# Two mixture-of-experts layers computed over gathered tiles of the chosen tokens instead of over all tokens

### Which function is being tuned?

```python
def _L2_ffn_ref(x, gate_w, gate_b, w1, b1, w2, b2):      # hidden 512
    raw_weights = jax.nn.softmax(flat_x @ gate_w + gate_b, axis=-1)
    top_w, top_idx = jax.lax.top_k(raw_weights, 2)
    gate_output = (jax.nn.one_hot(top_idx, 8) * top_w[..., None]).sum(axis=-2)
    h = jax.nn.gelu(jnp.einsum('td,edh->teh', flat_x, w1) + b1, approximate=False)
    expert_out = jnp.einsum('teh,ehd->ted', h, w2) + b2
    return jnp.einsum('ted,te->td', expert_out, gate_output)

def _L3_ffn_ref(x, router_w, w1, w2, w3):                 # hidden 256
    probs = jax.nn.softmax(x @ router_w, axis=-1)
    routing_weights, selected_experts = jax.lax.top_k(probs, 2)
    routing_weights = routing_weights / routing_weights.sum(axis=-1, keepdims=True)
    combine = zeros((T, 8)).at[arange(T)[:, None], selected_experts].add(routing_weights)
    h = silu(einsum('td,edf->tef', x, w1)) * einsum('td,edf->tef', x, w3) * combine[:, :, None]
    return einsum('tef,efd->td', h, w2)

t = t + _L2_ffn_ref(_ln_t(t), ...)
t = t + _L3_attn_ref(_ln_t(t), ...)
t = t + _L3_ffn_ref(_ln_t(t), ...)
```

### What was edited?

For each layer the kernel now finds each token's two experts, ranks the (token, expert) pairs by expert and gives every pair a slot. The slots of each expert are padded to whole tiles of 128, `NT` = 39 tiles in all. The list of the rows of each slot is built by products of one-hot matrices. GpSimd gathers each tile's normalised rows from DRAM (`xs_d`) with an indirect transfer and scatters each tile's results to DRAM (`ys_d`) with another. TensorE reads the tile's expert number into a register and takes that expert's weights, all of which lie split in on-chip memory (`wHL2`, `wHL3`). Afterwards the two result rows of each token are fetched; ScalarE scales the rows of the second choice, VectorE the rows of the first, and both are added to `t`. The weights of the first layer are loaded and split during the first attention (ScalarE high, GpSimd low), and those of the second during the first layer's tiles.

```diff
+TM = P
+NT = (TOPK * T + E * (TM - 1)) // TM
+NXG, NX, NYO = 6, 4, 3
+        def high2(act, experts):
+            for e in experts:
+                act.wait_ge(s_raw2[e // (E // 2)], 16)
+                act.activation(wHL2[:, e, 0, :], wraw2[:, e, 1, :], ACT.Copy).then_inc(s_h2, 1)
+        def low2(pool, experts):
+                pool.tensor_tensor(wHL2[:, e, 1, :], wraw2[:, e, 1, :], wHL2[:, e, 0, :].bitcast(F32), ALU.subtract)...
...
             products(0)
+            low2(pool, (0, 1))
             weights(0)
             products(1)
+            low2(pool, (2, 3))
             weights(1)
             ln_pool(pool, 1, 0)
+            low2(pool, range(4, E))
...   sync: the rows of every choice out to DRAM, and the results back
+                            sp.dma_start(by_place(xs_d, k, s), xc[:, s]).then_inc(z["xst"], 16)
+                for n in range(NYO):
+                    sp.wait_ge(st[n], st0[n] + 16 * len(range(n, NT, NYO)))
+                for c in range(NCH if layer == 1 else 2):
+                    fetch(sp, c)
...   gpsimd
+                def gather(j):
+                    if j >= NXG:
+                        pool.wait_ge(z["xt"], z0["xt"] + j - NXG + 1)
+                    pool.indirect_dma_start(xg[:, j % NXG, :], None, xs_d[:],
+                                            bass.IndirectOffsetOnAxis(idx[:, j:j + 1], 0)).then_inc(ld[j % NXG], 16)
+                def scatter(j):
+                    pool.wait_ge(z["yo"], z0["yo"] + j + 1)
+                    pool.indirect_dma_start(ys_d[:], bass.IndirectOffsetOnAxis(idy[:, j:j + 1], 0),
+                                            yo[:, j % NYO, :], None).then_inc(st[j % NYO], 16)
+                for j in range(NXG + 2):
+                    gather(j)
+                for j in range(NT):
+                    scatter(j)
+                    if j + NXG + 2 < NT:
+                        gather(j + NXG + 2)
...   scalar, tile by tile
+                    act.activation(xa[:, j % NX, :], ps[:, XB + j % 2, 0:P], ACT.Copy)...                      # high
+                    act.activation(hraw[:, j % 2, :], ps[:, HB + j % 2, 0:hid], ACT.Gelu if layer == 0 else ACT.Silu)...
+                    act.activation(hH[:, j % 2, :], ps[:, HTB + j % 2, 0:hid], ACT.Copy)...                    # hidden_high
...   tensor
+                def ranks(g):
+                    pe.matmul(o[:, lo:end], trib[:], maskb[:, lo:end, :], start=True, stop=False)
+                    for r in range(end - 1):
+                        x = pe.matmul(o[:, end - n:end], onesPb[:], maskb[:, r:r + 1, :].to_broadcast([P, n, E]), ...)
+                for q in range(CHK):
+                    for i in range(q * R * TOPK // CHK, (q + 1) * R * TOPK // CHK):
+                        x = pe.matmul(ps[:, MB, 0:2 * NT], lanes[:, i, :], rowno[:, i].rearrange("p a n -> p (a n)"), ...)
+                def tile_expert(j):
+                    return pe.value_load(ej[0:1, j:j + 1], min_val=0, max_val=E - 1)
+                def transposed(j):
+                    pe.transpose(ps[:, XB + j % 2, 0:P], xg[:, j % NXG, :], ident).then_inc(z["xt"], 1)
+                def up(j):
+                    e = tile_expert(j)
+                    if layer == 0:
+                        pe.matmul(o, oh[:, j:j + 1].to_broadcast([P, P]), biases[:, 0:up_cols], start=True, stop=False)
+                    pe.matmul(o, xa[:, j % NX, :], wh, start=layer == 1, stop=False)
+                    pe.matmul(o, xb[:, j % NX, :], wh, start=False, stop=False)
+                    pe.matmul(o, xa[:, j % NX, :], wl, start=False, stop=True).then_inc(z["up"], 1)
+                def hidden_transposed(j):
+                    for h in range(hc):
+                        x = pe.transpose(ps[:, HTB + j % 2, h * P:(h + 1) * P], hraw[:, j % 2, h * P:(h + 1) * P], ident)
+                def down(j):
+                    e = tile_expert(j)
+                    for h in range(hc):
+                        pe.matmul(o.rearrange("p (i n) -> p i n", i=2), hH[:, j % 2, h * P:(h + 1) * P], both, ...)
+                        if layer == 0 and h == 0:
+                            pe.matmul(o[:, 0:P], oh[:, j:j + 1].to_broadcast([P, P]), biases[:, F2:F2 + P], ...)
+                        x = pe.matmul(o[:, 0:P], hL[:, j % 2, h * P:(h + 1) * P], wHL[:, bass.ds(e, 1), 0, cols]..., ...)
+                for p in range(NT + 2):
+                    if p < NT:
+                        up(p)
+                    if 1 <= p < NT + 1:
+                        hidden_transposed(p - 1)
+                    if p + 2 < NT:
+                        transposed(p + 2)
+                    if p >= 2:
+                        down(p - 2)
...   vector: routing, then tile by tile low, (multiplied), hidden_low, result; at the end combine
+                centred(0)
+                masked(0)
+                centred(1)
+                masked(1)
+                starts()
+                slots()
+                rows_of_slots()
+                tables()
+                places_aside()
+                gates()
+                    for q in range(CHK):      # in slots()
+                        dve.tensor_tensor(lanes[:, some], lane_of[:, some, None].to_broadcast([P, RK // CHK, P]),
+                                          iotab[:][:, None].to_broadcast([P, RK // CHK, P]), ALU.is_equal)...
+                def result(j):
+                    dve.tensor_reduce(yo[:, j % NYO, :], o.rearrange("p (i n) -> p n i", i=2), AX.X, ALU.add)...
+        def weighted_rows(act, layer, c):
+                    x = act.activation(y_rows(1, s, b), y_rows(1, s, b), ACT.Copy, scale=gk[:, row(layer, s, b), 1:2])
+        def combine(dve, layer, c):
+                    x = dve.scalar_tensor_tensor(t[:, s, b, :], y_rows(0, s, b), gk[:, row(layer, s, b), 0:1], t[:, s, b, :], ALU.mult, ALU.add)
+            chv.done(dve.tensor_tensor(t[...], t[...], lnT[:, :, 2 * c * P:(2 * c + 2) * P], ALU.add))
```

More of the change, by code:

```diff
@@ L585, in weighted_there, with _ @@
                 engine.wait_ge(m2["wd"], s * (B - len(WPOOLS[0])) + len([x for x in range(q) if x not in WPOOLS[s]]) + 1)
+        @block2.sync
+        def _(sp):
+            for half in range(2):
+                e = slice(half * E // 2, (half + 1) * E // 2)
+                sp.dma_start(wraw2[:, e, 1, :], a["ex2"][e].rearrange("e p n -> p e n")).then_inc(s_raw2[half], 16)
+        def high2(act, experts):
[3 more added lines that the diff above has]
+        def low2(pool, experts):
+            for e in experts:
+                pool.wait_ge(s_h2, e + 1)
+                pool.tensor_tensor(wHL2[:, e, 1, :], wraw2[:, e, 1, :], wHL2[:, e, 0, :].bitcast(F32), ALU.subtract).then_inc(s_l2, 1)
         @block2.gpsimd
@@ L658, in _ @@
             values(1)
+            high2(act, range(4, E))
             sums(0)
@@ L899, in place, with y_rows, by_place @@
[L899 to L911, removed]
+        def y_rows(k, s, b):
+            return xc[:, s, b, :] if k == 0 else lnT[:, s, b * P:(b + 1) * P]
+        def by_place(dram, k, s):
+            return dram[1 + k * T + s * BLK:1 + k * T + (s + 1) * BLK].rearrange("(b p) c -> p b c", b=B)
@@ new lines, in fetch @@
+        def fetch(sp, c):
+            for b in (2 * c, 2 * c + 1):
+                sp.dma_start(both[:].rearrange("p (k b c) -> p k b c", k=TOPK * S, b=B)[:, :, b],
+                             ys_d[1:1 + TOPK * T].rearrange("(k b p) c -> b p k c", k=TOPK * S, b=B)[b]).then_inc(gathered[c], 16)
+        def weighted_rows(act, layer, c):
+            act.wait_ge(gathered[c], (layer + 1) * 16 * 2)
+            for b in (2 * c, 2 * c + 1):
+                for s in range(S):
+                    x = act.activation(y_rows(1, s, b), y_rows(1, s, b), ACT.Copy, scale=gk[:, row(layer, s, b), 1:2])
+            x.then_inc(y_weighted, 1)
@@ new lines, in combine @@
+        def combine(dve, layer, c):
+            dve.wait_ge(gathered[c], (layer + 1) * 16 * 2)
+            for b in (2 * c, 2 * c + 1):
+                for s in range(S):
+                    x = dve.scalar_tensor_tensor(t[:, s, b, :], y_rows(0, s, b), gk[:, row(layer, s, b), 0:1],
+                                                 t[:, s, b, :], ALU.mult, ALU.add)
+            chv.done(x)
+            chv.wait()
+            dve.wait_ge(y_weighted, layer * NCH + c + 1)
+            images = slice(2 * c, 2 * c + 2)
+            chv.done(dve.tensor_tensor(t[:, :, images, :].rearrange("p s b c -> p s (b c)"), t[:, :, images, :].rearrange("p s b c -> p s (b c)"),
+                                       lnT[:, :, 2 * c * P:(2 * c + 2) * P], ALU.add))
+            chv.wait()
@@ new lines, in row, with place @@
+        def row(layer, s, b):
+            return s * B + b if layer == 0 else b * S + s
+        def place(layer, r):
+            return (r // B, r % B) if layer == 0 else (r % S, r // S)
+        CHK = 4
```

(138 more changed lines are left out.)

594 lines of the change are left out of this document (271 added, 323 removed).

### What did one profiled run look like?

One profiled execution on the slowest core, in us unless ns is written; L12 is line 12 of the kernel. 1 busy time (PEld: TensorE's weight loads), 2 busy tenths in 40 slices (PEclk: granted clock), 3 DMA queues, 4 the chain that ended last, 5 costly groups with the idle time before them and its releaser, 6 DMA issues. The chain is left out here.

```text
span 660.2 us, 10008 instructions
## 1 busy us (share of the span) xinstructions
PE 610.4 (92%) x3182; PEld 483.8 (73%) x3182; DVE 533.9 (81%) x1153; ACT 400.6 (61%) x793; POOL 146.2 (22%) x117
## 2 busy tenths in 40 slices
PE   9999977998899999999997899999967989999996
PEld 4786555886678888887886777777746678888784
DVE  2537479976788778878788799999997799999987
ACT  4523121103778888888873799999974455555553
POOL 1092455763421101111011211111103011111200
PEclk9597586998899999999998555555557899999999
DMA  5000000002132210221000000000001152122201
GB/s 183 1 0 1 0 1 0 1 1 65 42 122 95 97 67 30 95 95 54 11 1 0 1 2 0 0 0 0 1 2 49 51 180 87 75 84 90 81 33 42
DMA packets 9987, 28.78 MB, mean 44 GB/s; under 512 B 992, under 2 KB 3296, under 8 KB 9824
## 3 DMA queue, kind: packets, MB, share of 16 engines
q1 hardware_dynamic: 9952, 28.34, 12.3%
HBM read 27.15 MB, written 1.18 MB: 43 GB/s over the span
## 5 line engine op out<-in xcount | busy, mean ns | idle before, releaser
L1343 DVE TENSOR_TENSOR hL<-hraw,hH 128x1024 fp32r<-128x1024 f32 (+1 forms) x128 | 131.4, 1053 | 34.4 <-ACT hH L1069 33.8
L1154 PE MATMUL ps<-xH,wH 128*128 128x512 f32 x256 | 103.4, 404 | 5.4 <-DVE xL L1219 2.5
L1073 ACT ACTIVATE hraw<-ps,bias 128x512 f32<-128x512 f32 x128 | 86.7, 686 | 28.8 <-PE ps L1156 27.0
L1155 PE MATMUL ps<-xL,wH 128*128 128x512 f32 x256 | 102.6, 401 | 0.0
L1156 PE MATMUL ps<-xH,wL 128*128 128x512 f32 x256 | 102.5, 400 | 0.0
L1001 POOL TENSOR_TENSOR wL<-wraw,wH 128x1024 fp32r<-128x1024 f32 (+1 forms) x16 | 35.7, 2229 | 230.4 <-DVE wH L1207 230.4
L1166 PE MATMUL ps<-hH,wH 128*128 128x512 f32 x192 | 76.0, 396 | 6.0 <-DVE hL L1343 6.0
L1168 PE MATMUL ps<-hH,wL 128*128 128x512 f32 x192 | 75.4, 393 | 0.0
L1167 PE MATMUL ps<-hL,wH 128*128 128x512 f32 x192 | 75.3, 392 | 0.0
L1069 ACT ACTIVATE hH<-hraw 128x1024 fp32r<-128x1024 f32 x64 | 67.5, 1055 | 1.0
L1078 ACT ACTIVATE hraw<-ps 128x512 f32<-128x512 f32 x64 | 38.3, 600 | 48.9 <-PE ps L1156 47.4
(11 more groups left out here) (248 smaller groups left out, 1200.7 us busy)
## 6 DMA issues: line engine op xcount, KB each, us to landing
G<-gates_scratch SPq DMA_DIRECT2D x30, 512.0 KB, 4.7
wraw<-in_ex SPq DMA_DIRECT2D x8, 514.5 KB, 6.3
wraw<-in_ex SPq DMA_DIRECT2D x8, 384.0 KB, 5.1
w<-in_pack SPq DMA_DIRECT2D x1, 1420.5 KB, 8.5
xs<-in_x SPq DMA_DIRECT2D x4, 256.0 KB, 4.8
G<-gates_scratch SPq DMA_DIRECT2D x4, 256.0 KB, 3.5
out<-acc SPq DMA_DIRECT2D x4, 256.0 KB, 2.1
w<-in_pack SPq DMA_DIRECT2D x1, 501.0 KB, 3.7
```

The lines of the kernel that those rows point to most:

```text
L1073: act.activation(hraw[:, k % 2, h, :], ps[:, h, :], ACT.Gelu, bias=bias[:, place(k, last)[0], h:h + 1]).then_inc(z["act"], 1)
L1154: pe.matmul(o, wH[:, p, at:at + P], xa, start=True, stop=False)
L1155: pe.matmul(o, wH[:, p, at:at + P], xb, start=False, stop=False)
L1343: dve.tensor_tensor(hL[:, k % 2, g * half:(g + 1) * half, :], src, hi.bitcast(F32), ALU.subtract).then_inc(z["hl"], 1)
```

### How long did it take before?

| | before |
|---|---|
| median of 3 runs | 659.07 us |
| the profiled execution's span | 660.2 us |
| TensorE busy (matmul) | 610.4 us, 92% |
| VectorE busy | 533.9 us, 81% |
| ScalarE busy | 400.6 us, 61% |
| GpSimd busy | 146.2 us, 22% |
| instructions | 10008 |

### Faster or slower?

New time over old: 0.9546, so faster.

The kernel after took 629.1 us (median of 6 runs, 627.61 to 633.15) against 660.12 us before (median of 6 runs, 658.16 to 663.75). The ratio is 0.9546, 95% interval 0.9513 to 0.9579: 4.5% faster.

What follows compares the result with a forecast made beforehand. The prediction took TensorE to bound the expert layers. Streams saving 116 us, less 48 for lists, 16 for joins and 3 for weight splits, gave 49 us saved: 610 us, range 570 to 660.

Steps and rivals of the forecast that it cites:

- TensorE bounds both layers before; streams from 309 to 193 us, 116 saved: Expert layers' products: TensorE is the limit before, and computing 39 gathered tiles cuts them from 309 to 193 us.
- 2.7 forecast: First expert layer's tiles: TensorE needs about 2.7 us a tile with register loads and waits, 105 us in all.
- The second layer paced by GpSimd's pair of indirect transfers at 2.2 us: Second expert layer's tiles: GpSimd's gather and scatter take 2.2 us a tile, 88 us in all.
- The forecast's 1.5 us of TensorE work: Second expert layer: TensorE needs about 1.5 us a tile, less than GpSimd's 2.2 us.
- Lists ahead of the first gather: 48 us over both layers: Before each expert layer's products: routing steps and first gather take about 28 us, some 4 spent before; 48 us lost.
- The joins: 5 us after the first layer and 11 at the end: After each expert layer: last scatter, fetch and weighted sums no longer hide behind products, costing about 5 and 11 us.
- Weight splits moved into the first attention: 3 us: First attention: splitting expert weights there, ahead of the expert layer, costs about 3 us.
- The other side, 4 us a tile or half clock: Both expert layers: slow indirect transfers or half clock give 312 us of streams, near 675 us; slower by over 1% 0.15.

### Why the prediction came out as it did

The forecast was 610 us, with a range of 570 to 660, and faster; the kernel took 629.1 us, 31 us less than before where 49 were forecast. **The main cause of the gain is the number of products: computing 39 tiles of gathered rows in place of all 2048 tokens for all 8 experts cut the two streams of products from 328.8 to 198.8 us. What limits it is that routing and joining do not run beside those products: 51.5 us are lost on the ways in, 39.0 on the ways out and 6.2 ahead of the first layer.** The total came within 19 us partly by luck: the streams saved 14 us more than forecast, and the joins cost 23 more, the lists and splits 7 more.

- *TensorE bounds both layers before; streams from 309 to 193 us, 116 saved.* Right in its mechanism, and low: 130.0 us were saved, as the old streams took 328.8 us with their stalls and the new ones 198.8. The new first layer runs at 2.62 us a tile (2.7 forecast) with TensorE busy 59.96 of 60 us.
- *The second layer paced by GpSimd's pair of indirect transfers at 2.2 us.* Right in kind, with a size slightly too small: 0.97 and 0.99 us with 0.30 us ahead of each, 2.57 us a pair. (39 tiles at 2.2 us are also 86 us, not the 88 of the sum; the layer's products took 96.5.) What was missed is the second limit just below. TensorE reads each tile's expert number into a register twice, and the gaps this leaves make its own chain about as slow. With plain stores from another engine the kernel took 617.35 us, with constant expert numbers 620.65, with both 581.59; the second layer's products took 90.8, 93.9 and 60.1 us against 96.5. The forecast's 1.5 us of TensorE work for such a tile is right (1.48 measured), but only with the weights taken at constant addresses, without the loads.
- *Lists ahead of the first gather: 48 us over both layers.* Right in size: 25.3 and 26.2 us, 51.5 together. In the first layer the way in is 36.8 us: 16.0 for logits, softmax and masks, 14.5 for the lists, 6.4 for the first gather and its transpose. With constant lists in their place the kernel took 613.51 us, some 16 less, and TensorE's filler products, put there to keep the clock up, held the first product beyond that.
- *The joins: 5 us after the first layer and 11 at the end.* **This is the step that failed, by its size:** 16.1 us to the first projection, 6.7 more in the second attention, 16.2 at the end, 39.0 in place of 16. The forecast named the transfers and sums but not the length of their chain. After the first layer's last product 8.6 us pass until the next part of the program begins, since all engines meet there and GpSimd, behind its last scatter, is the last to arrive (its DRAIN, the instruction ahead of that meeting, takes 7.64 us, to 309.2). SyncE was done at 306.3. Then come the sums, normalisation, transposes and splits, 10.5 us (309.46 to 319.92). Before, the matching steps ran beside the last products. At the end it is the round trip through DRAM: the scatter's landing (2.3 us), the fetch's landing (about 4 us), and 13.3 us of sums, transposes and stores. With the fetch taken off the end the last stretch fell from 20.6 to 12.9 us and the kernel took 620.34 us; the way out of the first layer stayed at 19.1 us. With each tile stored by SyncE in place of GpSimd's scatter that way out fell to 15.3 us. The 6.7 us within the second attention are from the traces alone: the scores start 11.6 us behind the first projection (319.92 to 331.50), where they started 6.7 us behind it (355.46 to 362.13), while VectorE still sums and normalises the second half of the tokens. The other 1.8 us were not followed.
- *Weight splits moved into the first attention: 3 us.* 6.2 us were measured up to the last variance, and the splits cost more than that, since the convolution blocks, which the change leaves alone, ended 1.9 us earlier in the profiled execution after (79.97 in place of 81.86 us; the granted clock between 15 and 35 us was 0.83 there and 0.66 before). VectorE's steps beside GpSimd's splits stretch: eight normalisation steps from 2.14 to 10.31 us. When four of the splits were moved behind the attention, these eight were back at 2.14 us, the next eight took 11.41, and the kernel took 637.16 us, about 7 us more than the changed one. So those splits lay in the better of the two places, where about 3.5 of their 8 us were paid and the rest hidden behind TensorE's products. The two VectorE steps that write `sc` beside the other four splits took 2.8 us each in place of 0.7, 4.2 us together by the traces; that was not run alone.

- *The other side, 4 us a tile or half clock.* Neither came: 2.62 and 2.57 us, with a granted clock of 1.00, the 2.4 GHz level, in both streams. The sum behind this rival was wrong too: 312 us of streams in place of 193 add 119 us to the forecast of 610, which is 729 us and not 675.

### What carries over to other kernels?

Work that is saved inside a full stream pays at the stream's rate, but whatever makes the stream possible, lists ahead and joins behind, pays at full price when it stands alone: count those chains step by step, transfers' landings included, before the saving. When a pipeline's pace is set by one engine, look how far below it the next one lies, as here two edits that took 6 and 3 us off a layer's products alone took 36 off together. And before long GpSimd operations go beside VectorE steps, ask which of these are on the chain.

### What did the runs show of the hardware?

- A VectorE `tensor_scalar` between on-chip tiles in float32 beside a long GpSimd `tensor_tensor` waits for it whole: of the 32 such steps of the changed kernel the median took 340 ns and the longest 2390 ns, just over one GpSimd operation (2353 ns). The first attention's `sc` step went from 0.69 to 2.77 us in the same way, and a bfloat16 step of the list making, which writes `rowno`, took 0.55 us ahead of a GpSimd product in the first layer and 2.66 us beside it in the second. The Trainium skill says so in "SBUF — State Buffer", section "SBUF: two separate sides": VectorE and GpSimd share a port pair as an exclusive lock, not as a split bandwidth. The traces agree, in three places of the program.
- In the streams shown GpSimd spends 0.94 to 0.99 us of busy time on an indirect transfer of 128 rows of 512 bytes (1.2 us on the first layer's first), and 0.30 us more pass before the next.
- After GpSimd's last indirect transfer the change to the next block took 6.7 us in two kernels, with and without fetches behind it. The trace has it as GpSimd's DRAIN at the end of the part, 7.64 us in both, and 5.39 us where GpSimd had made gathers alone.
- A register load on TensorE, with the weights then taken at the address it gives, costs little in a dense stream (3.9 us for 39 tiles of two loads) and much in a thin one: with GpSimd's limit out of the way it is the difference between 90.8 and 60.1 us for 39 tiles, about 0.4 us a load.
- The granted clock fell at different times in executions of the same code. Between 15 and 35 us, in the convolution blocks that no edit touches, it was 0.83 in the changed kernel and 0.66 with plain stores, TensorE being busy for over 19 of the 20 us in both, and the blocks ended at 80.0 and 83.2 us.
